# A token table kept as separate gathers for its lower parts, and a weight prologue in another order

## The chip, the cores and the metric

The kernel runs on one core of a Trainium2 chip. Its time is the device time of one execution in microseconds (us), the median of several runs. Engines are named as in the profile: PE (matrix products), DVE (vector), ACT (scalar with activation functions), POOL (GpSimd), SP (the queue that only issues DMAs).

## What is computed

16 sequences of 512 tokens go through three parts. Cut to its core, the reference is:

```python
h = tok(idx)                                 # 8192 x 1024: bias + 4 rows of a table, by the last 4 tokens
h = h + ssm(layernorm(h))                    # Win to 128, 4 layers of (gated long convolution, FFN 128-512-128), Wout to 1024
h = h + dense(layernorm(h))                  # 1024 x 1024, W + sum_e coeff_e scale_e B_e A_e, and a bias

def tok(idx):                                # vocab 1024, order 4
    for k in range(4): logits = logits + Wt[k][context[..., k]]     # Wt[k]: 1025 x 1024
```

## The kernel before, in words

Rows are handled as 64 tiles of 128 tokens; four tiles are a sequence. A tile's logits are built in a ring `G` of 16 slots of 1152 columns: 1024 token columns and 128 columns that hold the same row already multiplied by `Win` (its "projected" row). ACT fills a slot with the bias (`fill`, L554), then POOL adds to it, one after another, four gathered table rows (parts q = 0 to 3) with accumulating indirect DMAs (`gather`, L426). A part waits until the part before it has landed. `tokens(t, q)` adds the 1024 token columns from `tok_wt`, `projected(t, q)` the 128 columns from `ptab`, and `whole(t, q)` all 1152 in one DMA from a combined table. There are two such tables in DRAM, `comb_lo` (parts 0 and 1) and `comb_hi` (parts 2 and 3). Their token columns are copied from `tok_wt` by eight DMAs each on SP (`copy_rows`, L382 and L384; seven of 256 rows or, for the last of a part, 257 rows), their projected columns come from `rows_out` (L330 to L344). Tiles 16 to 23 are built before `comb_lo` exists and use `tokens` and `projected` for parts 0 and 1. From tile 24 on all parts are `whole`.

The program has nine rounds of eight steps. Round n takes two sequences through the four layers: in step k, one is in its convolution (`cx`, POOL's rotations L530 and L531, DVE's scans L1325, `back` L1331) and the other in its FFN (PE L819 to L821, ACT L679, PE L916). Beside them a step finishes one tile of the round before: `end_sum` (DVE L1299) adds the last projection to the ring's row, then come statistics, the turn of the normed tile (PE L722, DVE L1312) and 48 matmuls of the dense part (PE L898 to L900), and the result leaves in two DMAs (`out<-AR`, `out<-oh`). After `end_sum` the slot is filled again (`refill`, ACT L554). A hand-written table `GATHERS` says for every step which parts POOL gathers for the next round, in an early (E, before the rotations) and a late (T, after them) group:

```python
GATHERS[2] = [[(1, 1)], [(2, 0), (0, 3), (1, 2)]]          # L41: step k = 2, E group, T group: (tile of the round, part)
GATHERS[7] = [[(5, 3)], [(7, 0), (6, 2), (7, 1), (6, 3)]]
```

POOL runs its instructions in this order: the reciprocal roots of the step (`rstd`, L474 and L476: `rs_c` for the convolution, `rs_f` for the FFN, `rs_l` for the last norm), the E group, the two rotations, `rs_e`, the T group, `rs_i` for finished tiles. So a gather that waits for a landing holds all that stands behind it, the next step's `rs_c` first, and PE waits for what DVE norms with `rs_c` and `rs_f` (`z_conv`, `z_ffn`, both L1168).

Round 0 has no dense part and prepares the weights beside its eight steps: `table_half` (PE L773) multiplies 17 halves of the token table by `Win` as blocks of it arrive (`block_in`, L317; two SBUF places, so a block waits until the one two before is used), `lora` (L838) and DVE L1342 to L1352 build the dense weights, `largest_lora_b` and `largest_lora_a` (L1359 to L1377) find their scale, `direct` (L801) projects the sequences that have no `ptab` yet. `HALVES`, `BLOCKS` and `DIRECT` say which step takes which piece:

```python
HALVES = {0: ([], [], [0, 1, 2, 3]), 1: ([4, 5], [], [6, 7]), 2: ([8], [], [9, 10, 11]), 3: ([12], [], [13, 14, 15]), 4: ([16], [], [17])}
DIRECT = {(0, 5): [8, 9], (0, 6): [10, 11], (1, 0): [12, 13, 14, 15]}
```

SP issues in program order and waits in place: blocks 0 and 1, `w2`, blocks 2 to 7 with `rows_out` three behind, the remaining weights, the sixteen copies, and then, from the last step of round 1 on, the outputs. The outputs before that are issued by ACT (L629, L672).

## Time and profile before

| | us |
|---|---|
| median of 3 runs | 1760.53 (1760.13 to 1760.65) |
| profiled execution | 1756.18 |
| its span, first to last instruction | 1754.1 |
| PE busy, DVE busy, POOL busy in the span | 1544.7, 1346.3, 916.2 |

The granted clock of PE is 0.962 on average over the span. A round is read from one start of POOL's rotation in step 1 to the next round's (L530 at 386.24, 595.01 and 772.74 us). In the queue list of the page q0 carries POOL's gathers (146.82 MB, 46.7% of 16 engines' span) and q1 SP's and ACT's transfers (79.45 MB, 12.5%).

### The profile page before, as it was taken

The page shows a single profiled execution, that of the slowest core. Times are in us where ns is not written, and L with a number is a line of the kernel's source. Part 1 is how long each engine was busy: PE and PEld are TensorE (multiplying, and loading weights), DVE is VectorE, ACT ScalarE, POOL GpSimd, SP SyncE. Part 2 cuts the span into 40 slices and gives each one's busy share as a digit, 9 for nine tenths or more (in the row PEclk, how much of TensorE's full clock was granted, in tenths as well). Part 3 has the DMA queues.
Part 4 walks back from the last instruction along what each step waited for, and adds up shares of the span by engine and source line. Part 5 has one row for each costly group of instructions (what it writes and reads, how often), then busy time and mean ns, then how long its engine had stood idle before and what let it go on. Part 6 is the DMA issues. An engine that isn't in the chain of part 4 may idle for free.

```text
span 1754.1 us, 21484 instructions
## 1 busy us (share of the span) xinstructions
PE 1544.7 (88%) x7059; PEld 802.8 (46%) x7059; DVE 1346.3 (77%) x3224; ACT 532.9 (30%) x723; POOL 916.2 (52%) x957
## 2 busy tenths in 40 slices
PE   3478867779987799989998999899989998999999
PEld 2344434344443355445554454455544554455444
DVE  7536486858876788888888889788978897878453
ACT  3222232333322233323333333333333333232200
POOL 5724454338764576656674666466756664322100
PEclk9799988889999899999999999999999999999999
DMA  9987995447975476837783868377747773000011
GB/s 226 227 260 210 291 243 105 120 117 141 208 142 108 79 145 142 159 72 148 141 158 71 158 132 160 72 152 146 151 82 138 144 151 70 24 25 25 30 43 48
DMA packets 82421, 230.76 MB, mean 132 GB/s; under 512 B 8572, under 2 KB 19076, under 8 KB 81416
## 3 DMA queue, kind: packets, MB, share of 16 engines
q0 software_dynamic: 39168, 146.82, 46.7%
q1 hardware_dynamic: 41416, 79.45, 12.5%
q10 hardware_dynamic: 1728, 3.15, 0.5%
q8 instruction: 56, 0.92, 0.2%
q14 instruction: 53, 0.43, 0.1%
HBM read 191.63 MB, written 54.55 MB: 140 GB/s over the span
## 4 chain that ended last, share of the span: by engine, by line
PE 50%; DMA 16%; DVE 12%; POOL 11%; issue 7%; ACT 3%; SPq 0%; POOLq 0%; DVEq 0%; ACTq 0%
PE FO L898 8%; PE FO L899 8%; PE FO L900 8%; PE TF L916 8%; DMA G<-comb_hi,idx_hi 6%; POOL G L426 4%; DMA G<-tok_wt,idx_sb 2%; DMA G<-ptab,idx_sb 2%; DMA G<-tok_w 2%; PE FW L722 2%; PE TF L722 2%; DMA out<-AR 2%; PE TC L722 2%; ACT fg L679 2%; POOL rs_c L476 1%
## 5 line engine op out<-in xcount | busy, mean ns | idle before, releaser
L898 PE MATMUL FO<-we,ezT 128*128 128x512 f16 x1024 | 394.7, 385 | 0.0
L899 PE MATMUL FO<-we,ezT 128*128 128x512 f16 x1024 | 394.3, 385 | 0.0
L900 PE MATMUL FO<-we,ezT 128*128 128x512 f16 x1024 | 393.0, 384 | 0.0
L916 PE MATMUL TF<-fg,w 128*128 128x512 f32 x512 | 242.3, 596 | 0.0
L625 ACT ACTIVATE conv<-TC,par 128x512 f32<-128x512 f32 x64 | 49.8, 777 | 467.0 <-PE TC L722 467.0
L426 POOL DMA_INDIRECT G<-comb_hi,idx_hi x96 | 157.8, 1643 | 49.4 <-issue 25.8
L426 POOL DMA_INDIRECT G<-comb_lo,idx_sb x80 | 137.8, 1723 | 87.3 <-ACT G L554 36.1
L1325 DVE TENSOR_TENSOR_SCAN conv<-sm,conv 128x512 f32<-128x512 f32 x128 | 174.5, 1404 | 10.9 <-POOL conv L530 10.6
L426 POOL DMA_INDIRECT G<-tok_wt,idx_sb x80 | 131.1, 1639 | 75.6 <-DMA G<-tok_wt,idx_sb 42.9
L900 PEld LDWEIGHTS FO<-we,ezT 128*128 128x128 f16 x1024 | 101.5, 99 | 124.8 <-issue 6.9
L679 ACT ACTIVATE fg<-F1a,b1p,sm 128x512 f32<-128x512 f32 x128 | 99.4, 776 | 185.8 <-PE F1a L821 185.4
L899 PEld LDWEIGHTS FO<-we,ezT 128*128 128x128 f16 x1024 | 101.5, 99 | 105.1 <-issue 5.5
L898 PEld LDWEIGHTS FO<-we,ezT 128*128 128x128 f16 x1024 | 101.8, 99 | 103.3 <-issue 6.8
L474 POOL TENSOR_TENSOR ve_c<-mv_c,eps_t 128x4 f32<-128x4 f32 x64 | 14.5, 227 | 247.4 <-DVE mv_c L1163 247.1
L1312 DVE SCALAR_TENSOR_TENSOR ezT<-FW,ezT 128x1024 f16<-128x1024 f32 x64 | 78.0, 1219 | 76.9 <-ACT ezT L684 76.9
L722 PE MATMUL TC<-ident,conv 128*128 128x128 f32 x512 | 81.1, 283 | 56.7 <-DVE conv L1168 39.8
L916 PEld LDWEIGHTS TF<-fg,w 128*128 128x128 f32 x512 | 95.2, 192 | 74.8 <-issue 62.6
L474 POOL TENSOR_TENSOR ve_e<-mv_e,eps_t 128x1 f32<-128x1 f32 x64 | 30.8, 481 | 181.4 <-DVE mv_e L1163 179.7
L530 POOL TENSOR_TENSOR conv<-conv,cosT 128x512 f32<-128x512 f32 x64 | 92.9, 1452 | 55.0 <-ACT conv L625 55.0
L679 ACT ACTIVATE fg<-F1b,b1p,sm 128x512 f32<-128x512 f32 x128 | 99.0, 773 | 72.3 <-PE F1b L821 72.3
L722 PEld LDWEIGHTS TC<-ident,conv 128*128 128x128 f32 x512 | 63.8, 144 | 103.0 <-DVE conv L1168 46.6
L1299 DVE SCALAR_TENSOR_TENSOR AR<-FW,sm,G 128x1024 f32<-128x1024 f32 x64 | 82.2, 1284 | 22.4 <-DMA out<-AR 10.0
(234 smaller groups left out, 2928.3 us busy)
## 6 DMA issues: line engine op xcount, KB each, us to landing
out<-AR SPq DMA_DIRECT2D x58, 256.0 KB, 4.6
out<-oh SPq DMA_DIRECT2D x58, 256.0 KB, 3.2
we<-tok_w SPq DMA_DIRECT2D x8, 1024.0 KB, 16.3
G<-tok_w SPq DMA_DIRECT2D x8, 1024.0 KB, 15.3
comb_hi<-tok_wt SPq DMA_DIRECT2D x6, 1024.0 KB
comb_lo<-tok_wt SPq DMA_DIRECT2D x6, 1024.0 KB
...
comb_hi<-tok_wt SPq DMA_DIRECT2D x2, 1028.0 KB
```

Of the source, the lines that this page charges most:

```text
L426: nc.gpsimd.indirect_dma_start(dst, None, table, bass.IndirectOffsetOnAxis(ap=rows.bitcast(u32), axis=0), compute_op=ALU.add).then_inc(don ...
L530: nc.gpsimd.tensor_tensor(cxc, cx, cosT[:, L, :], ALU.mult).then_inc(c_rot, 1)
L625: nc.scalar.activation(cx, TC[:, :], ACT.Silu, bias=pcol("ln1_b", L), scale=pcol("ln1_w", L)).then_inc(c_x, 1)
L679: nc.scalar.activation(fg[:, c, :], F1[c % 2][:, :], ACT.Silu, bias=b1p[:, FC * Lf + c:FC * Lf + c + 1], scale=wds[:, 1:2]).then_inc(f_g, 1)
L722: last = nc.tensor.transpose(dst[:, P * t:P * t + P], src[:, P * t:P * t + P], ident[:, :])
L898: mm(FO[:, o], zh, we[:, v, 0, o], start=v == 0, stop=False)
L899: mm(FO[:, o], zh, we[:, v, 1, o], start=False, stop=False)
L900: last = mm(FO[:, o], zl, we[:, v, 0, o], start=False, stop=v == VC - 1)
L916: return mm(TF[:, :], w2[:, Lf, c, :], fg[:, c, :], start=c == 0, stop=c == FC - 1)
L1299: V.scalar_tensor_tensor(out=h2[k % 2], in0=FW[:, :], scalar=wds[:, 2:3], in1=G[:, tau % RING, 0:VOCAB], op0=ALU.mult, op1=ALU.add).then_i ...
L1312: V.scalar_tensor_tensor(out=ezT[k % 2][:, 1, :], in0=FW[:, :], scalar=ZUP, in1=ezT[k % 2][:, 0, :], op0=ALU.mult, op1=ALU.subtract).then_ ...
L1325: V.tensor_tensor_scan(dst, rb, src, u0[:, L:L + 1], ALU.mult, ALU.add).then_inc(c_scan, 1)
```

## The change

`comb_lo` goes, with its eight copies (L382), its projected rows and the 80 `whole` gathers from it. In its place parts 0 and 1 of every tile from 16 on are a `tokens` and a `projected` gather each; parts 2 and 3 stay `whole` from `comb_hi`. Outputs of round 2 are issued from ACT too. At step 0 of a round `rstd_f` stands ahead of the last T gather, and on DVE the statistics of the round's last tile (`tile_stats`) move from the end of step 0 to step 1, behind `z_ffn`. The rest is the prologue: `w1` is loaded into two ring slots, so that `w2` can be loaded first; blocks and halves are shifted; the first half of `ffn_wt` is loaded after block 7; the tokens of tiles 8 to 11 of round 0's table are gathered in steps 0 to 2 instead of 2 to 4; `largest_lora_b` is split over steps 3 and 4, `low_halves` and `scans` come ahead of the dense weights' sums, and two of the four `direct` tiles of (1, 0) move to (0, 7).

```diff
+APART = TILES
 EARLY_TOKENS = [
+    [[], [(0, 0), (1, 0), (0, 1), (1, 1), (2, 0), (3, 0)]],
+    [[(2, 1)], [(3, 1), (0, 2), (1, 2), (2, 2)]],
+    [[(3, 2)], [(0, 3), (1, 3), (2, 3), (3, 3)]],
     [[], []],
     [[], []],
-    [[(0, 0)], [(1, 0), (2, 0), (3, 0), (0, 1)]],
-    [[(1, 1)], [(2, 1), (3, 1), (0, 2), (1, 2)]],
-    [[(2, 2)], [(3, 2), (0, 3), (1, 3), (2, 3), (3, 3)]],
...
-STATS_FIRST = [[], [], [], [], [], [0, 1], [2, 3], [4, 5]]
-HALVES = {0: ([], [], [0, 1, 2, 3]), 1: ([4, 5], [], [6, 7]), 2: ([8], [], [9, 10, 11]), 3: ([12], [], [13, 14, 15]), 4: ([16], [], [17])}
-BLOCKS = {1: [2, 3], 2: [4, 5], 3: [6, 7], 4: [8]}
-DIRECT = {(0, 5): [8, 9], (0, 6): [10, 11], (1, 0): [12, 13, 14, 15]}
-COPY_ORDER = [(q, n) for q in (2, 3, 0, 1) for n in range(4)]
+STATS_FIRST = [[], [], [], [0, 1], [2, 3], [], [], [4, 5]]
+HALVES = {0: ([], [], [0, 1]), 1: ([2, 3, 4], [], [5, 6]), 2: ([7], [], [8, 9, 10]), 3: ([11], [], [12, 13, 14]), 4: ([15], [], [16, 17])}
+BLOCKS = {0: [0], 1: [1, 2], 2: [3, 4], 3: [5, 6], 4: [7, 8]}
+DIRECT = {(0, 5): [8, 9], (0, 6): [10, 11], (0, 7): [12, 13], (1, 0): [14, 15]}
+COPY_ORDER = [(q, n) for q in (2, 3) for n in range(4)]
...
-        w1f = w2[:, :, :, :].rearrange("p a b c -> p (a b c)")
+        w1f = G[:, 10:12, :].rearrange("p t c -> p (t c)")[:, 0:DEPTH * DFF]
...
             sp.wait_ge(s_g[STEPS - 1], 16)
+            sp.dma_start(w2[:, :, :, :], w2t).then_inc(s_w2, 16)
             block_in(0)
             block_in(1)
-            sp.wait_ge(s_lo, 1)
-            sp.dma_start(w2[:, :, :, :], w2t).then_inc(s_w2, 16)
...
-                if q < 2:
-                    sp.dma_start(comb_lo[rows, 0:VOCAB], tok_wt[rows, :]).then_inc(s_cw[q], 16)
-                else:
-                    sp.dma_start(comb_hi[rows.start - HALF:rows.stop - HALF, 0:VOCAB], tok_wt[rows, :]).then_inc(s_cw[q], 16)
+                sp.dma_start(comb_hi[rows.start - HALF:rows.stop - HALF, 0:VOCAB], tok_wt[rows, :]).then_inc(s_cw[q], 16)
...
-                        if part == T and r.n == 1:
+                        if part == T and r.n >= 1:
                             for t, q in r.gathers(k, E):
-                                if q < 2 and t >= 2 * STEPS:
+                                if q < 2 and 2 * STEPS <= t < APART:
                                     projected(t, q)
...
-                            if t < 3 * STEPS and q < 2:
+                            if r.ffn_first(k + 1) and k == 0 and part == T and (t, q) == r.gathers(k, T)[-1]:
+                                rstd("f", TPS, f_mv, f_ve, f_rs, STEPS * p + k)
+                            if t < APART and q < 2:
                                 tokens(t, q)
                                 if part == T:
                                     projected(t, q)
...
                     if r.ffn_first(k):
                         z_ffn()
+                        for t in r.stats_at(0)[-1:]:
+                            tile_stats(t)
...
-                    if r.n == 1 and k >= 2:
+                    if r.n in (1, 2) and tau >= 2:
                         act.wait_ge(e_out, 2 * (tau - 2) + 1)
                         nc.scalar.dma_start(out[bass.ds((tau - 2) * P, P), 0:HV], h2[k % 2][:, 0:HV]).then_inc(s_out[k % 2], 16)
...
-                            if k == 4:
-                                largest_lora_b()
+                            if k in (3, 4):
+                                largest_lora_b(4 - k)
```

How the rows of an engine move is shown at three places. First POOL in step 6 of round 2 and of every later round that gathers, from the E gather ahead of the rotations to `rs_c` of step 7. `G<-comb_lo` is `whole` of parts 0 and 1, `G<-tok_wt` is `tokens`, `G<-ptab` is `projected`. Before:

```order
L426 DMA G<-comb_lo,idx_sb 128x1152
L530 TENSOR_TENSOR conv<-conv,cosT 128x512
L531 TENSOR_TENSOR conv<-conv,sinT 128x512
L474 TENSOR_TENSOR ve_e<-mv_e,eps_t 128x1
L476 TENSOR_TENSOR rs_e<-ve_e,mhalf 128x1
L426 DMA G<-comb_lo,idx_sb 128x1152
L426 DMA G<-comb_hi,idx_hi 128x1152 x2
L426 DMA G<-comb_lo,idx_sb 128x1152
L474 TENSOR_TENSOR ve_i<-mv_i,eps_t 128x1
L476 TENSOR_TENSOR rs_i<-ve_i,mhalf 128x1
L474 TENSOR_TENSOR ve_c<-mv_c,eps_t 128x4
```

And with the change:

```order
L420 DMA G<-tok_wt,idx_sb 128x1024
L523 TENSOR_TENSOR conv<-conv,cosT 128x512
L524 TENSOR_TENSOR conv<-conv,sinT 128x512
L465 TENSOR_TENSOR ve_e<-mv_e,eps_t 128x1
L467 TENSOR_TENSOR rs_e<-ve_e,mhalf 128x1
L420 DMA G<-ptab,idx_sb 128x128
L420 DMA G<-tok_wt,idx_sb 128x1024
L420 DMA G<-ptab,idx_sb 128x128
L420 DMA G<-comb_hi,idx_hi 128x1152 x2
L420 DMA G<-tok_wt,idx_sb 128x1024
L420 DMA G<-ptab,idx_sb 128x128
```

Three more gathers stand between the rotations and the next `rs_c`; in steps 2 to 5 it is two more (the first `ptab` belongs to the E group's tile).

Second, SP at the copies. Before:

```order
L377 DMA AR<-lora_a 128x2048
L384 DMA comb_hi<-tok_wt 256x1024 x3
L384 DMA comb_hi<-tok_wt 257x1024
L384 DMA comb_hi<-tok_wt 256x1024 x3
L384 DMA comb_hi<-tok_wt 257x1024
L382 DMA comb_lo<-tok_wt 256x1024 x3
L382 DMA comb_lo<-tok_wt 257x1024
L382 DMA comb_lo<-tok_wt 256x1024 x3
L382 DMA comb_lo<-tok_wt 257x1024
L398 DMA out<-AR 128x512
```

And with the change:

```order
L374 DMA AR<-lora_a 128x2048
L378 DMA comb_hi<-tok_wt 256x1024 x3
L378 DMA comb_hi<-tok_wt 257x1024
L378 DMA comb_hi<-tok_wt 256x1024 x3
L378 DMA comb_hi<-tok_wt 257x1024
L392 DMA out<-AR 128x512
```

Eight copies are gone; two of 257 rows remain. SP's first output is now one of round 2's last step.

Third, DVE at the seam of two rounds, from the end of step 0 to the start of step 1. Before:

```order
L1312 SCALAR_TENSOR_TENSOR ezT<-FW,ezT 128x1024
L1177 BN_STATS st_i<-G 128x6 x2
L1181 BN_AGGR mv_i<-st_i 128x2
L1168 TENSOR_SCALAR fz<-hA,mv_f,rs_f 128x128 x4
L1262 SCALAR_TENSOR_TENSOR hB<-G,rs_i,bin_row 128x128 x4
```

And with the change:

```order
L1314 SCALAR_TENSOR_TENSOR ezT<-FW,ezT 128x1024
L1166 TENSOR_SCALAR fz<-hA,mv_f,rs_f 128x128 x4
L1175 BN_STATS st_i<-G 128x6 x2
L1179 BN_AGGR mv_i<-st_i 128x2
L1262 SCALAR_TENSOR_TENSOR hB<-G,rs_i,bin_row 128x128 x4
```

The norm for the FFN (`fz`) no longer stands behind the statistics of the last tile, which wait for that tile's last gather.

## Rows read from the trace of the kernel before

**Rows 1.** Page, part 1: engine, busy us, share of the span, instructions.

```profile
PE 1544.7 (88%) x7059; PEld 802.8 (46%) x7059; DVE 1346.3 (77%) x3224; ACT 532.9 (30%) x723; POOL 916.2 (52%) x957
```

**Rows 2.** Windows: us, busy time by engine, granted clock, DMA share, GB/s.

```profile
386.24:595.01 208.77, 176.38 (x793) 88.17 (x792) 157.14 (x373) 62.16 (x85) 136.79 (x132) 0.94 0.67 135
...
595.01:772.74 177.73, 167.98 (x792) 85.77 (x792) 154.92 (x373) 60.86 (x82) 111.60 (x117) 0.99 0.67 131
...
930.00:970.00 40.00, 34.44 (x159) 17.62 (x157) 31.16 (x88) 12.46 (x18) 22.39 (x26) 0.91 0.45 83
```

**Rows 3.** Chain of waits, 400 to 620 us: start us, us, what.

```profile
453.73 10.13 DMA G<-ptab,idx_sb
...
496.74 9.52 DMA G<-ptab,idx_sb
...
536.54 34.79 DMA out<-AR
```

**Rows 4.** DMA view, 322 to 366 us: rate in 40 slices.

```profile
GB/s 395 361 26 26 26 30 26 26 26 26 26 26 26 26 26 26 26 26 30 26 26 26 26 26 26 26 26 26 26 26 30 26 41 26 26 26 78 145 406 406
```

**Rows 5.** DMA issues, 425 to 500 us: KB each, us to landing.

```profile
comb_lo<-tok_wt SPq DMA_DIRECT2D x1, 1028.0 KB
...
G<-ptab,idx_sb POOLq DMA_INDIRECT x7, 10.7
```

**Rows 6.** DMA issues, 600 to 1440 us.

```profile
G<-comb_lo,idx_sb POOLq DMA_INDIRECT x77, 6.9
...
G<-comb_hi,idx_hi POOLq DMA_INDIRECT x77, 7.7
```

**Rows 7.** Tile ptab, 388 to 396 us: the one projected gather issued there.

```profile
DMA to landing us min/median/max: 6.9/6.9/6.9
```

**Rows 8.** Timeline of POOL, 470 to 491 us: start, us, instruction, idle before.

```profile
475.64 2.11 POOL L426 DMA_INDIRECT G<-ptab,idx_sb  x1 [0.19 <-issue]
...
482.01 1.55 POOL L426 DMA_INDIRECT G<-comb_hi,idx_hi  x1 [0.30 <-issue]
...
485.78 1.55 POOL L426 DMA_INDIRECT G<-comb_hi,idx_hi  x1 [2.21 <-DMA G<-ptab,idx_sb]
...
488.19 0.19 POOL L474 TENSOR_TENSOR ve_c<-mv_c,eps_t 128x4 f32<-128x4 f32 x1
```

**Rows 9.** Timeline of POOL, 842 to 975 us.

```profile
848.57 0.20 POOL L474 TENSOR_TENSOR ve_c<-mv_c,eps_t 128x4 f32<-128x4 f32 x1 [5.13 <-DVE mv_c L1163]
...
869.32 0.20 POOL L474 TENSOR_TENSOR ve_c<-mv_c,eps_t 128x4 f32<-128x4 f32 x1 [5.13 <-DVE mv_c L1163]
...
890.08 0.20 POOL L474 TENSOR_TENSOR ve_c<-mv_c,eps_t 128x4 f32<-128x4 f32 x1 [2.06 <-DVE mv_c L1163]
...
906.34 1.55 POOL L426 DMA_INDIRECT G<-comb_lo,idx_sb  x1 [3.74 <-DMA G<-comb_lo,idx_sb]
...
909.43 1.53 POOL L426 DMA_INDIRECT G<-comb_hi,idx_hi  x1 [1.54 <-DMA G<-comb_hi,idx_hi]
```

**Rows 10.** Timeline of DVE and PE, 938 to 942 us.

```profile
938.96 1.29 DVE L1177 BATCH_NORM_STATS2 st_i<-G 128x6 f32<-128x512 f32 x2 [2.52 <-DMA G<-comb_hi,idx_hi]
...
941.63 0.69 PE L722 MATMUL TF<-ident,fz 128*128 128x128 f32 x2 [2.97 <-DVE fz L1168]
```

**Rows 11.** Chain of waits, 60 to 370 us.

```profile
66.27 39.34 DMA G<-tok_w
...
161.41 23.29 DMA we<-tok_w
...
355.79 2.05 PE TC L801 x16
...
370.64 1.64 POOL G L426
```

**Rows 12.** Timeline of PE, 184 and 230 us.

```profile
184.84 6.16 PE L773 MATMUL FO<-we,ezT 128*128 128x512 f32 x8 [5.03 <-DMA we<-tok_w]
...
230.67 1.11 PE L722 MATMUL TC<-ident,conv 128*128 128x128 f32 x4 [8.38 <-DVE conv L1168]
```

More of the change, by code:

```diff
@@ L74, in program @@
 def program(nc, idx, tok_wt, tok_w, cols, tok_b, win, bin_, w1t, w2t, woutt, bout, ffn_wt, ffn_bias,
-            lora_a, lora_bt, out, ptab, comb_lo, comb_hi):
+            lora_a, lora_bt, out, ptab, comb_hi):
     f32, f16, bf16, i32 = mybir.dt.float32, mybir.dt.float16, mybir.dt.bfloat16, mybir.dt.int32
@@ L184, in program @@
         cm2, sm2 = S(108), S(112)
+        lmax = S(116, 2)
         def pcol(name, n=0, w=1):
@@ L358, in _ @@
                     sp.dma_start(lb[1], lora_bt[:, 1, :]).then_inc(s_lb, 16)
-                if b == 4:
-                    for v in range(0, VC // 2, 2):
-                        sp.dma_start(weff[:, v:v + 2, :], ffn_wt[:, v:v + 2, :]).then_inc(s_weff, 16)
+            for v in range(0, VC // 2, 2):
+                sp.dma_start(weff[:, v:v + 2, :], ffn_wt[:, v:v + 2, :]).then_inc(s_weff, 16)
             sp.wait_ge(s_turns, 2)
@@ L405, in _ @@
             sp.wait_ge(s_ptl, 16)
-            sp.wait_ge(s_cp[0], 16 * 7)
-            sp.wait_ge(s_cp[1], 16 * 4)
-            for q in range(ORDER):
+            sp.wait_ge(s_cp[0], 16 * 4)
+            sp.wait_ge(s_cp[1], 16 * 2)
+            for q in (2, 3):
                 sp.wait_ge(s_cw[q], 64)
@@ L451, in whole @@
                     pool.wait_ge(s_fill, t + 1)
[L452 removed]
+                for n in (2, 3):
                     pool.wait_ge(s_cw[n], 64)
[L454 to L457 removed]
+                pool.wait_ge(s_cp[0], 16 * 4)
+                pool.wait_ge(s_cp[1], 16 * 2)
+                if t < APART:
+                    pool.wait_ge(s_gp[t % STEPS], 32 * (t // STEPS - 1))
                 after(pool, s_g[t % STEPS], 64 * (t // STEPS) + 16 * q)
[L459 to L462 removed]
+                gather(G[:, t % RING, :], comb_hi, idx_hi[:, t, q - 2:q - 1], s_g[t % STEPS])
             nc.gpsimd.memset(t4, 0.5).then_inc(s_pl, 1)
@@ L540, in body @@
                     gathers(T)
-                    if r.ffn_first(k + 1) and k == 0:
+                    if r.ffn_first(k + 1) and k == 0 and not [t for t, q in r.gathers(k, T) if t >= 2 * STEPS]:
                         rstd("f", TPS, f_mv, f_ve, f_rs, STEPS * p + k)
@@ L563, in _ @@
             nc.scalar.activation(rad, mag, ACT.Tanh).then_inc(s_rad, 1)
-            for t in range(TPS, RING - TPS):
+            for t in range(TPS, 10):
                 fill(t)
@@ L582, in rows_copied @@
                     act.wait_ge(s_ptd[b % 2], 16 * (b // 2))
-                    act.wait_ge(s_cp[b % 2], 16 * (b // 2 + (2 if b in (6, 8) else 0)))
+                    after(act, s_cp[b % 2], {6: 32, 7: 16, 8: 48}.get(b, 0))
                 w = ROWS - 8 * 512
@@ L654, in last_high @@
                         act.wait_ge(l_zT, 2 * (p - 1) + k + 1)
+                        if r.n == 1 and k == 0:
+                            act.wait_ge(s_lad, VC)
                         if r.n >= 2:
@@ L1275, in body @@
                             stats_last()
+                        if r.first and k == 6:
+                            largest_found(2)
                         if layers:
@@ L1424, in body @@
                         end_low()
-                        for t in r.stats_at(k)[-1:]:
-                            tile_stats(t)
+                        if not r.layers:
+                            for t in r.stats_at(k)[-1:]:
+                                tile_stats(t)
                     else:
@@ L1439, in body @@
                             largest_known(2, dmax)
+                        if not r.ffn_first(k):
+                            low_halves(not (r.first and k == 1), True)
+                        if r.first and k == 6:
                             dense_scale()
@@ L1442, in body @@
                             lora_sum(i)
-                        if not r.ffn_first(k):
-                            low_halves(not (r.first and k == 1), True)
+                        if layers:
+                            scans()
                         for i in r.lora_early(k):
                             lora_low(i)
-                        if layers:
-                            scans()
                         if end:
@@ L1523 @@
     ptab = nc.dram_tensor("ptab", (ROWS, DIM), mybir.dt.float32, kind="Internal").ap()
-    comb_lo = nc.dram_tensor("comb_lo", (HALF, WIDE), mybir.dt.float32, kind="Internal").ap()
     comb_hi = nc.dram_tensor("comb_hi", (HALF, WIDE), mybir.dt.float32, kind="Internal").ap()
-    program(nc, *args, out, ptab, comb_lo, comb_hi)
+    program(nc, *args, out, ptab, comb_hi)
     r = run_bass_kernel_spmd(nc, [arrays], core_ids=[0])
```

72 lines of the change are left out of this document (32 added, 40 removed), and 4 rows, old and new, of the table EARLY_TOKENS.

## Prediction, made before the change was run

> **What bounds the kernel now.** I read the page first. PE is busy for 88% of the span and no other engine for over 77% [rows 1], so a gain has to come from stretches where PE waits. The windows of whole rounds show where these are: from step 1 to the next round's step 1 round 1 takes 208.77 us and round 2 177.73 us [rows 2], for the same 792 matmuls. So 31 us are lost in round 1 alone. In a steady stretch a step takes 20.75 us (869.32 less 848.57 [rows 9]), and eight steps would be 166; the other 12 us of round 2 lie at the seam of two rounds.
>
> The chain of waits of round 1 shows what its steps hang on: the landing of a projected gather, step after step, and then for 34.79 us an output that SP issued [rows 3]. In the DMA view the copies of 257 rows are seen alone: for most of 44 us the whole core moves 26 GB/s [rows 4]. One of them was still to be issued after 425 us, and in that stretch a projected gather landed after 10.7 us in the median [rows 5], where one issued at 392 us took 6.9 [rows 7] and the wide gathers of later rounds take 6.9 and 7.7 [rows 6]. The Trainium skill says the same of such a copy in DMA: Bandwidth & Descriptors, section "Why a DMA increments its semaphore by 16 and not by 1": an SP transfer is spread over the largest number up to 16 that divides its slowest dimension, and 257 leaves one engine; 26 GB/s agrees.
>
> **The change, part by part.** The sum is made against the profiled execution, span 1754.1 us, 1756.18 us with what lies around it; the median of the runs is 1760.53, 4.35 more, which I add at the end.
>
> (1) Round 1 without the lower table's copies. The slow copy that is issued after 425 us [rows 5] is one of `comb_lo`'s and goes, and so do the copies that SP's first output queues behind. Round 1 already gathers its tiles in six pieces, so its order of work on POOL hardly changes. What it loses against round 2 is 208.77 less 177.73, **31.0 us** [rows 2], and I take all of it. Ends: 20, if the remaining `comb_hi` copy of 257 rows, one whole step of it at 26 GB/s [rows 4], reaches into the round and leaves half of the eight steps' waits of about 2.2 us [rows 8]; and 33, if the outputs, now on ACT throughout, also free the DMAs a little.
>
> (2) Six gathers in place of four in rounds 2 to 6. One gather holds POOL for 1.55 to 2.11 us, and 0.30 to issue [rows 8], so I take 1.9. In steps 2 to 5 two more are 3.8 us, and POOL waits 5.13 us for DVE ahead of `rs_c` [rows 9]: nothing, while the landings are in time. That is decided by part 2 of a tile, issued 8.2 us after its second projected part started (482.01 + 1.55 - 475.64 and the 0.3 of an issue [rows 8]); a landing of 6.9 [rows 7] leaves 1.3. If that cover went, each us over 8.2, less the 1.3 that POOL would still have, would be a us a step. In step 6 three more are 5.7 us against 2.06 idle ahead of `rs_c` [rows 9] and 1.7 of waiting inside the step: about 2.0 us late, of which PE feels 1.9. In step 7 two more stand in the places where POOL now waits 3.74 and 1.54 us for landings [rows 9], so nearly nothing is added; in step 1 of the next round one projected gather stands ahead of the chain, 1.9 us.
>
> (3) The seam. PE waits 2.97 us for `fz`, which stands behind the statistics of the last tile, and these wait 2.52 us for its last gather [rows 10]. Behind it PE runs at a granted clock of 0.91 in the mean of 930 to 970 [rows 2]; the idle time ahead is what it followed. With `fz` moved ahead the 2.97 goes; what is late next is the sequence start (`i_rs`, L1262), which still needs that tile, so I count 3.2 us back, with the clock: the same statistics are now in step 1, and add no work. (2) and (3) together: 1.9 + 1.9 - 3.2 = +0.6 us a round, for six rounds (1 to 6) **+4 us**. Ends: -2 a round, if step 6's lateness is absorbed, to +4, if it is not and the seam keeps its wait: -12 to +24.
>
> (4) The prologue, in four terms. Step 0 waits for the last half of block 1, a load of 39.34 us [rows 11]; with two halves in step 0 in place of four it waits for block 0, about 8 us earlier less 1 MB of `w2` ahead of it at some 220 GB/s (4.7 us): -3. Step 3 waits for a block whose load took 23.29 us [rows 11], behind `ffn_wt` and behind rows for `comb_lo`; PE idles 5.03 there [rows 12], and ACT and SP lose about 2.5 more on the same queue; both go: -7.5. In step 5 PE idles 8.38 us [rows 12] while DVE finds the largest weight; half of it moves to a step with room, I count -5. At step 0 of round 1, two of four direct tiles move to step 7 (a tile's products alone are 2.05 us [rows 11]), and cost there what they save here; but `rs_f` no longer stands behind the gather at 370.64 [rows 11], which had waited for ACT's refill: -5. Together **-20.5 us**. Ends: -10, if step 0 gains nothing (1 MB more ahead, early gathers beside it) and step 5's work shows elsewhere; -28, if step 5's idle time goes whole and the refill's wait of round 1 too. The tokens that now come in steps 0 to 2 move no more bytes, they move earlier; I cost them at nothing, because they are done beside loads, and at up to 4 us if they delay block 0, which is in the first end.
>
> Sum: 1754.1 - 31.0 + 4 - 20.5 = 1706.6 us of span, 1708.7 with what lies around it, 1713 with the 4.35 us by which the median stands above the profiled execution.
>
> **The rivals.** (a) *A six-piece order is slow by itself.* If projected gathers land after 9 to 10 us for the number of DMAs in flight and not for the copies, all rounds to 6 run at round 1's pace. Two chain steps lie 43.01 us apart (453.73 to 496.74 [rows 3]), 21.5 us a step in place of 20.75; for six steps 4.5 us, at the three steps of the seam 2.5 us each of later landing: 12 us a round, 60 for rounds 2 to 6; and of round 1's 31 only about 10, the late output's, come back. 1754.1 - 10 + 60 - 20.5 = 1783.6, or 1790: slower. The point from which it decides is a landing of 8.2 us. For it: rounds 2 to 6 would have q0 as full as round 1 (DMA share 0.67 in both [rows 2]). Against: 6.9 at 392 us in the same round [rows 7], with the same order but ahead of the last slow copy.
>
> (b) *The remaining slow copies.* The two of `comb_hi` stay, 43 us each, and now the projected rows are awaited a little earlier. If the second reaches past the start of round 1's gathers, (1) gives 20 and the prologue 10: 1754.1 - 20 - 10 + 4 = 1728, or 1734. For it: the slow stretch ends at 366 [rows 4], only 20 us ahead of round 1's window [rows 2]. Against: the loads ahead of it get fewer.
>
> (c) *More than I count.* The seam gives back more than step 6 takes, -2 a round, and the prologue 25: 1754.1 - 31 - 12 - 25 = 1686, or 1692.
>
> (d) *The prologue is bound by its bytes.* Then blocks and weights only change places, (4) is 0 to +5, and step 6 costs 4 a round: 1754.1 - 25 + 24 + 3 = 1756, or 1762, no change. Against: the idle times of rows 12 are waits behind named transfers.
>
> **How the numbers follow.** The forecast has a chance of 0.58, (b) 0.16, (c) 0.14, (d) 0.05, (a) 0.07. A measurement of this kernel can tell about 0.2% from no change, 3.5 us. Forecast, (b) and (c) are faster, and one in five of (d): faster 0.89; same 0.04; slower 0.07. The predicted time is the forecast's, 1713 us. The range takes in (b) with its bounds and most of (c): 1685 to 1744; (a) and (d) are left out, and the far side of (c).
>
> **What would show it.** Right for (1): no output or copy in the chain of round 1, projected landings under 8 us, and a round 1 within 3 us of round 2. Right for (2): POOL's idle time ahead of `rs_c` near 1.3 to 1.5 in steps 2 to 5, none in step 6. Right for (3): PE's wait for `fz` at the seam under 1 us. Right for (4): the rotation of step 1 of round 1 at about 366 us in place of 386.24. The prediction is wrong if rounds 2 to 6 take over 182 us, if projected landings stay at 9 us or more without a slow copy beside them, or if that first mark is past 376.

## The result and the profile after

The changed kernel takes 1769.67 us in the median of 10 runs (1764.54 to 1775.26), the kernel before 1760.33 in the runs beside it. The ratio is 1.0061 with a 95% interval of 1.0043 to 1.0080: slower by 0.6%, a small step but clear of the noise, where 1713 us was forecast. The profiled execution took 1764.54 us, the least of the ten, with a span of 1762.6; below it is set against before's span of 1754.1, also among the least of its runs. The windows and steps below are those of one profiled execution of each kernel; where that one lies far from its kernel's median, the text says so.

The page, and the windows of round 1 and the two rounds after it, each from step 1 to the next round's step 1, as in [rows 1] and [rows 2] of before:

```profile
PE 1549.5 (88%) x7059; PEld 801.0 (45%) x7059; DVE 1342.2 (76%) x3224; ACT 533.7 (30%) x724; POOL 1034.3 (59%) x1037
```

```profile
380.66:569.46 188.80, 174.27 (x792) 87.74 (x792) 154.92 (x373) 61.45 (x83) 136.04 (x133) 0.95 0.65 122
569.63:753.94 184.31, 169.16 (x792) 85.91 (x792) 154.98 (x373) 61.41 (x83) 136.32 (x134) 0.98 0.68 126
753.94:938.00 184.06, 168.65 (x792) 85.82 (x792) 155.00 (x373) 61.48 (x83) 135.85 (x134) 0.99 0.68 126
```

The first number of a row is the length. Round 1 came down from 208.8 to 188.8, but rounds 2 and 3 went up from 177.7 to 184.3 and from 179.0 to 184.1, with the same PE work and 24 us more of POOL. By POOL's first rotation of each step 1 (L530 before, L523 now) the 8.5 us of the span divide like this:

| stretch | before | after | difference | forecast |
|---|---|---|---|---|
| start to step 1 of round 1 | 386.2 | 380.7 | -5.5 | -20.5 |
| round 1 | 208.8 | 188.8 | -20.0 | -30.4 |
| rounds 2 to 5, mean of one | 178.4 | 184.3 | +5.9 | +0.6 |
| round 6 | 176.8 | 187.3 | +10.5 | +0.6 |
| step 1 of round 7 to the end | 268.5 | 268.5 | 0.0 | 0 |

So four terms failed: the prologue gained a quarter of what I counted, round 1 gained two thirds, six-piece rounds cost ten times what I counted, and round 6 has 4.6 us more that I had no term for. The landings were not the reason. In the DMA view of the later rounds, beside [rows 6]:

```profile
G<-ptab,idx_sb POOLq DMA_INDIRECT x75, 4.6
G<-comb_hi,idx_hi POOLq DMA_INDIRECT x75, 7.1
G<-tok_wt,idx_sb POOLq DMA_INDIRECT x74, 6.3
```

A projected gather lands after 4.6 us, far inside the 8.2 at which I had put the turn to the slow rival (a), and in round 1 (390 to 480 us) after 4.5.

What the rounds wait for stands on POOL's timeline. In step 1, behind the refill by ACT, first before:

```profile
962.07 1.63 POOL L426 DMA_INDIRECT G<-comb_lo,idx_sb  x1 [5.22 <-ACT G L554]
964.00 1.55 POOL L426 DMA_INDIRECT G<-comb_hi,idx_hi  x1 [0.30 <-issue]
...
965.87 1.03 POOL L476 TENSOR_TENSOR rs_c<-ve_c,mhalf 128x4 f32<-128x4 f32 x1
```

and with the change:

```profile
949.08 1.56 POOL L420 DMA_INDIRECT G<-tok_wt,idx_sb  x1 [3.59 <-ACT G L547]
950.94 1.55 POOL L420 DMA_INDIRECT G<-ptab,idx_sb  x1 [0.30 <-issue]
952.80 1.55 POOL L420 DMA_INDIRECT G<-comb_hi,idx_hi  x1 [0.30 <-issue]
...
954.67 1.03 POOL L467 TENSOR_TENSOR rs_c<-ve_c,mhalf 128x4 f32<-128x4 f32 x1
```

```profile
955.74 1.11 DVE L1166 TENSOR_SCALAR conv<-hA,mv_c,rs_c 128x128 f32<-128x128 f32 x4 [2.24 <-POOL rs_c L467]
956.90 0.66 PE L717 MATMUL TC<-ident,conv 128*128 128x128 f32 x4 [2.04 <-DVE conv L1166]
```

Three gathers in place of two stand between the refilled slot and `rs_c`, and DVE waits 2.24 us for it, and PE 2.04 us for DVE. In steps 5 and 6:

```profile
1037.48 0.20 POOL L465 TENSOR_TENSOR ve_c<-mv_c,eps_t 128x4 f32<-128x4 f32 x1 [1.56 <-DVE mv_c L1161]
...
1056.10 1.54 POOL L420 DMA_INDIRECT G<-tok_wt,idx_sb  x1 [0.30 <-issue]
1057.94 1.54 POOL L420 DMA_INDIRECT G<-ptab,idx_sb  x1 [0.30 <-issue]
...
1060.35 0.19 POOL L465 TENSOR_TENSOR ve_c<-mv_c,eps_t 128x4 f32<-128x4 f32 x1
...
1063.27 1.62 POOL L420 DMA_INDIRECT G<-comb_hi,idx_hi  x1 [0.38 <-issue]
```

At the end of step 5 there are 1.56 us of idle time left ahead of `rs_c` (1037.48), where 1.3 to 1.5 had been forecast. At the end of step 6 there is none, and `ve_c` comes 22.9 us after the last one (1060.35), not 20.75.

### The profile page after: what moved, and what is told of

It is laid out like the page before. It is cut to its first block, busy times and chain, and to the rows that moved or that the text cites. A ratio compares the mean times of both kernels' runs of the same rounds, so it can differ in the third digit from the quotient of the medians.

```text
span 1762.6 us, 21613 instructions
## 1 busy us (share of the span) xinstructions
PE 1549.5 (88%) x7059; PEld 801.0 (45%) x7059; DVE 1342.2 (76%) x3224; ACT 533.7 (30%) x724; POOL 1034.3 (59%) x1037
## 4 chain that ended last, share of the span: by engine, by line
PE 52%; POOL 16%; DVE 12%; DMA 9%; issue 7%; ACT 4%; POOLq 0%; DVEq 0%; SPq 0%; ACTq 0%
PE TF L911 8%; PE FO L893 8%; PE FO L894 8%; POOL G L420 8%; PE FO L895 8%; DMA we<-tok_w 3%; DMA G<-comb_hi,idx_hi 3%; PE FW L717 2%; DMA G<-tok_wt,idx_sb 2%; PE TC L717 2%; PE TF L717 2%; PE FO L768 2%; POOL rs_c L467 2%; ACT fg L674 2%; POOL rs_f L467 1%
## 5 line engine op out<-in xcount | busy, mean ns | idle before, releaser
L893 PE MATMUL FO<-we,ezT 128*128 128x512 f16 x1024 | 390.3, 381 | 0.0
L894 PE MATMUL FO<-we,ezT 128*128 128x512 f16 x1024 | 390.0, 381 | 0.0
L895 PE MATMUL FO<-we,ezT 128*128 128x512 f16 x1024 | 389.8, 381 | 0.0
L420 POOL DMA_INDIRECT G<-tok_wt,idx_sb x160 | 260.1, 1625 | 114.7 <-DMA G<-tok_wt,idx_sb 57.2
L911 PE MATMUL TF<-fg,w 128*128 128x512 f32 x512 | 247.7, 606 | 0.7 <-ACT fg L674 0.7
L420 POOL DMA_INDIRECT G<-ptab,idx_sb x96 | 172.2, 1794 | 25.9 <-issue 25.9
L1327 DVE TENSOR_TENSOR_SCAN conv<-sm,conv 128x512 f32<-128x512 f32 x128 | 169.4, 1365 | 10.9 <-POOL conv L523 10.6
L420 POOL DMA_INDIRECT G<-comb_hi,idx_hi x96 | 152.9, 1593 | 36.3 <-issue 29.3
L465 POOL TENSOR_TENSOR ve_e<-mv_e,eps_t 128x1 f32<-128x1 f32 x64 | 20.3, 317 | 180.2 <-DVE mv_e L1161 178.2
L523 POOL TENSOR_TENSOR conv<-conv,cosT 128x512 f32<-128x512 f32 x64 | 93.4, 1459 | 48.6 <-ACT conv L618 48.5
L679 ACT ACTIVATE ezT<-FW 128x1024 f16<-128x1024 f32 x64 | 65.5, 1023 | 100.9 <-PE FW L717 96.9
```

Of the source, the lines that this page charges most:

```text
L420: nc.gpsimd.indirect_dma_start(dst, None, table, bass.IndirectOffsetOnAxis(ap=rows.bitcast(u32), axis=0), compute_op=ALU.add).then_inc(don ...
L523: nc.gpsimd.tensor_tensor(cxc, cx, cosT[:, L, :], ALU.mult).then_inc(c_rot, 1)
L679: nc.scalar.activation(ezT[k % 2][:, 0, :], FW[:, :], ACT.Copy, scale=ZUP).then_inc(e_zh, 1)
L893: mm(FO[:, o], zh, we[:, v, 0, o], start=v == 0, stop=False)
L894: mm(FO[:, o], zh, we[:, v, 1, o], start=False, stop=False)
L895: last = mm(FO[:, o], zl, we[:, v, 0, o], start=False, stop=v == VC - 1)
```

## The experiments

Twelve kernels ran, in three groups. "First mark" is the rotation of step 1 of round 1. The length of a step is the time from its rotation on POOL to the next step's.

### Group 1: which part does what

**Before, with the copies of 257 rows cut.** Of the sixteen copies four have 257 rows, the last of each part.

```diff
-COPY_ORDER = [(q, n) for q in (2, 3, 0, 1) for n in range(4)]
+COPY_ORDER = [(q, n) for q in (2, 3, 0, 1) for n in range(5)]
-    rows = slice(... 256 * n + 256 if n < 3 else VOCAB + 1)
+    rows = slice(... min(256 * n + 256, VOCAB + 1))
```

> The kernel before, with each copy of 257 rows cut into 256 rows and 1 row; nothing else. Theory 1 (round 1 loses its 31 us to the slow copies of 257 rows): the round from 386 to 595 us falls from 208.8 to 180 to 190, projected gathers land in under 8.2 us, rounds 2 to 6 stay at 177 to 179; the time is 1735 to 1742 us. Rival (the waits of round 1 come from six gathers a step, whatever else runs): round 1 stays within 4 us of 208.8, projected landings stay at 9 to 11 us, the time stays within 5 us of before.

Measured: 1738.02 us, ratio 0.9884 (0.9867 to 0.9901). The windows of rounds 1 and 2, and the landing of projected gathers in the stretch of [rows 5]:

```profile
388.40:573.70 185.30, 170.56 (x793) 86.18 (x792) 155.25 (x373) 61.78 (x84) 134.48 (x132) 0.98 0.68 124
573.70:753.10 179.40, 168.31 (x792) 85.60 (x792) 155.71 (x373) 61.36 (x83) 111.51 (x118) 0.99 0.67 129
```

```profile
DMA to landing us min/median/max: 3.8/4.3/5.4
```

Round 1 falls by 23.5 us, from 208.8 to 185.3, and the landing from 10.7 to 4.3. It was the copies of 257 rows that held the gathers, and the late output too: one row apart from the other 256 is all it takes. The 6 us by which round 1 still exceeds round 2 lie in steps 2, 6 and 7 and the next step 0, where six pieces cost their time in the runs below.

**Before, with six pieces everywhere.** The table, its copies, rows and wide gathers go, as in the change; prologue, outputs and seam stay.

```diff
+APART = TILES
...
-                            if t < 3 * STEPS and q < 2:
+                            if t < APART and q < 2:
                                 tokens(t, q)
```

> The kernel before, with the lower table gone and all parts 0 and 1 as two gathers, but prologue, outputs and seam as before. Theory 1 (the change loses in rounds 2 to 6 because POOL has two to three more gathers ahead of the next step's rs_c in steps 1, 6 and 7): rounds 2 to 6 at 183 to 187 us in place of 177 to 179, round 1 at 186 to 192, the first mark (rotation of step 1 of round 1) within 5 us of 386; the time is 1768 to 1780 us, above before. Rival (the loss comes from the seam's new order or from outputs on ACT): rounds 2 to 6 stay at 177 to 180, the time is 1735 to 1745.

Measured: 1771.68 us, ratio 1.0069 (1.0046 to 1.0093). Rounds 1 and 2:

```profile
387.40:573.53 186.13, 171.19 (x791) 86.30 (x792) 154.88 (x373) 60.57 (x82) 136.21 (x133) 0.97 0.68 123
573.53:761.33 187.80, 172.81 (x793) 87.05 (x792) 154.80 (x373) 61.24 (x83) 136.04 (x133) 0.96 0.68 124
```

Round 1 gains 22.6 us, and each of rounds 2 to 6 pays: 187.8, 189.6, 185.7, 187.9 and 185.4, a mean of 187.3 against 178.1, or 9.2 a round. This execution took 1776.64 us, 5.0 above its kernel's median (the runs lie between 1763.53 and 1782.94), and the one of before 3.3 below its own; brought to the two medians it is some 7.5 a round. This part of the change alone makes the kernel as slow as the whole change does. PE at the seam waits longer for `fz` than the 2.97 us of [rows 10]:

```profile
941.38 1.11 PE L716 MATMUL TF<-ident,fz 128*128 128x128 f32 x4 [3.82 <-DVE fz L1162]
```

**The change with the lower table back.** Everything else is the changed kernel.

```diff
-APART = TILES
+APART = 3 * STEPS
```

> The changed kernel with the lower table back for tiles 24 and up (its copies and wide gathers as before), so that prologue, outputs and seam are those of the change. Theory 1: rounds 2 to 6 at 176 to 179 us, round 1 at 200 to 210 (the slow copies are back), first mark 378 to 383; the time is 1750 to 1758. Rival (the seam's order or ACT's outputs cost the rounds their 6 us): rounds 2 to 6 at 183 or more, the time over 1780.

Measured: 1764.62 us, ratio 1.0029 (1.0018 to 1.0041), 7 us above the upper end that I gave. Rounds 2 to 5 take 178.8 to 180.0, so seam and outputs cost them a us at most and gain nothing; round 1 is at 210.3 with the slow copies back; the first mark is 381.9. But round 6 takes 182.9 in place of 176.8, and its last part, step 0 of round 7, 36.6 us in place of 31.7. In this run all outputs of round 1 are on ACT and land within 9 us, where [rows 3] had one that took 34.79, and the round is as slow as ever: the late output was not what it lost its time to.

**The same, copies cut.** The edit is that of the first run.

> The same with each copy of 257 rows cut into 256 and 1. Theory 1: as e3, but round 1 at 178 to 190: the time is 1728 to 1738, the fastest of the four and below both kernels. Rival (round 1's waits are not the slow copies'): within 5 us of e3.

Measured: 1741.23 us, ratio 0.9898 (0.9882 to 0.9915). Round 1 is 188.0, rounds 2 to 5 are 178.8 to 179.6, as expected; step 0 of round 7 again takes 37.2 and puts the time 3 us over what I gave. It stays behind the first run: the prologue's 5 us are lost in round 1 and in round 7.

The 4.6 us of round 6 stand on POOL in step 0 of round 7, after and before:

```profile
1474.81 0.20 POOL L465 TENSOR_TENSOR ve_f<-mv_f,eps_t 128x4 f32<-128x4 f32 x1 [3.38 <-DVE mv_f L1161]
...
1476.29 1.65 POOL L420 DMA_INDIRECT G<-comb_hi,idx_hi  x1 [0.18 <-issue]
...
1485.34 0.19 POOL L465 TENSOR_TENSOR ve_i<-mv_i,eps_t 128x1 f32<-128x1 f32 x1 [6.52 <-DVE mv_i L1179]
```

```profile
1467.96 2.11 POOL L426 DMA_INDIRECT G<-comb_hi,idx_hi  x1 [0.22 <-issue]
1471.87 0.19 POOL L474 TENSOR_TENSOR ve_f<-mv_f,eps_t 128x4 f32<-128x4 f32 x1 [1.80 <-DVE mv_f L1163]
...
1476.72 0.21 POOL L474 TENSOR_TENSOR ve_i<-mv_i,eps_t 128x1 f32<-128x1 f32 x1 [2.74 <-DVE mv_i L1181]
```

The new place of `rs_f` is ahead of the last T gather of step 0, which in rounds 1 to 6 is one of tile 0. Round 7 gathers no tile 0; there the last T gather is part 3 of tile 63, which the next sequence is waiting for. It now stands behind `ve_f`, which waits 3.38 us for DVE, and is issued 18.8 us after the step's rotation (1457.52) in place of 14.1 (1453.85).

### Group 2: step 1, the seam, and the prologue

**The change, step 1 relieved, round 7 mended.**

```diff
-    [[(0, 1)], [(1, 0), (0, 2)]],
-    [[(1, 1)], [(2, 0), (0, 3), (1, 2)]],
-    [[(2, 1)], [(3, 0), (1, 3), (2, 2)]],
+    [[(0, 1)], [(1, 0)]],
+    [[(1, 1)], [(2, 0), (0, 2), (1, 2)]],
+    [[(2, 1)], [(3, 0), (0, 3), (1, 3), (2, 2)]],
...
-    ... (t, q) == r.gathers(k, T)[-1]:
+    ... (t, q) == r.gathers(k, T)[-1] and p < ROUNDS - 1:
```

The statistics of tile 0 move from step 3 to 4.

> The changed kernel with two small edits in places that don't touch: part 2 of tile 0 is gathered in step 2 instead of 1, its part 3 in step 3 and its statistics in step 4 (so step 1 has one gather fewer ahead of rs_c, step 3 one more); and in round 7 rs_f stands behind the last gather again. Theory 1 (what a round loses in steps 1 to 2 is one gather's time on POOL ahead of rs_c, and steps 2 to 5 have room): steps 1 and 2 together 42.2 us in place of 40.4 before and of the change's 42.2 now fall to 40 to 41, steps 3 and 4 stay at 20.8; the round of 184.5 falls to 182 to 183. Step 0 of round 7 falls from 36.5 to 31.5 to 33. In all 1769.7 less 12 to 17: 1753 to 1758 us. Rival (landings, not POOL's instructions, set step 1): steps 1 and 2 stay at 42; then only round 7's 4 us are saved, 1765.

Measured: 1752.46 us, ratio 0.9968 (0.9954 to 0.9982): 17 less than the change, and a little faster than before. Steps 1 and 2 of round 2 take 19.2 and 20.9 us (the change 20.5 and 21.7, before 19.2 and 20.0), steps 3 and 4 stay at 20.8, step 0 of round 7 is back at 31.8. Step 1's loss was POOL's time for gathers ahead of `rs_c`. In the other rounds steps 1 and 2 are 39.3 to 40.6 together, against 41.2 to 42.2 in the change; before has 39.2 to 39.5 there in rounds 2 to 6, not the 40.4 that I set as before's. The rounds as wholes are not at 182 to 183 in this execution: 183.7, 185.7, 184.8, 183.2 and 180.7, because steps 6 and 7 vary, 24.3 and 25.6 us in round 3; the last run below bears on what they vary with. So the two profiled executions show round 1 5.2 us shorter, rounds 2 to 5 as long as in the change (whose profiled execution was the least of ten), and round 6 6.6 shorter, 4.7 of them in step 0 of round 7. The medians of ten runs each are 17 apart; that the 12 us beyond round 7 are 2 in each of six rounds fits the steps, but is not shown by whole rounds.

**Lower table, copies cut, old seam.**

```diff
-                            if r.ffn_first(k + 1) and k == 0 and part == T and (t, q) == r.gathers(k, T)[-1]:
-                                rstd("f", TPS, f_mv, f_ve, f_rs, STEPS * p + k)
...
                         z_ffn()
-                        for t in r.stats_at(0)[-1:]:
-                            tile_stats(t)
```

> The run before last of the first four (lower table back, copies cut, prologue of the change) with the seam as before: rs_f behind the last gather, the last tile's statistics at the end of step 0. Theory 1: step 0 of round 7 falls from 37.2 to 31.5 to 33, rounds 2 to 5 stay within 1 us (the seam's order is worth nothing there: the chain goes through the last landing and i_rs): 1734 to 1738 us. Rival (the seam's order gains 3 us a round, as I forecast): rounds 2 to 5 rise to 182 and the time to 1748.

Measured: 1732.78 us, ratio 0.9840 (0.9822 to 0.9858), somewhat under what I gave. Step 0 of round 7 fell to 34.1 with a shorter step 1 behind it (17.6 in place of 21.8); rounds 2 to 5 are 178.2 to 180.6. In rounds with wide rows the seam's new order is worth nothing. In one and the same step 0 (of round 4) PE waits for `fz` with the old order, and with the new one (the run before this) for the norm of the convolution:

```profile
919.09 0.66 PE L724 MATMUL TF<-ident,fz 128*128 128x128 f32 x4 [2.89 <-DVE fz L1173]
```

```profile
925.57 0.66 PE L726 MATMUL TC<-ident,conv 128*128 128x128 f32 x4 [2.44 <-DVE conv L1175]
```

In the change it is the same. What became of the 2.97 us that PE waited for `fz` [rows 10] shows on PE at the same seam:

```profile
934.16 0.66 PE L717 MATMUL TC<-ident,conv 128*128 128x128 f32 x4 [2.80 <-DVE conv L1166]
...
938.67 0.70 PE L717 MATMUL TC<-ident,lzn 128*128 128x128 f32 x4 [2.55 <-ACT lzn L642]
```

The wait for `fz` is gone, as forecast, and in its place PE waits 2.80 us for the norm of the convolution, which goes through the last tile's last landing, its statistics, `rs_i` and `rs_c`, and 2.55 for the last norm: step 0 takes 33.2 us as before.

**The run with the old seam, early tokens where they were.** The first five rows of `EARLY_TOKENS`, and `STATS_FIRST`, are those of before.

> The same as the run with the old seam, and the early tokens of tiles 8 to 11 (and their statistics) in steps 2 to 4 as before, blocks and halves as in the change. Theory 1 (the lead of step 0 is lost in step 2 because a block's load is issued later, as its place is used later): step 2 of round 0 stays above 31 us. Theory 2 (it is lost because the early tokens crowd the DMAs): step 2 falls to 26 to 28, and the first mark by some 5 us, to 378. Time 1730 to 1742.

Measured: 1731.13 us, ratio 0.9837 (0.9820 to 0.9853), the lowest median of the study, though not clear of the run before it. Step 2 of round 0 falls from 31.7 to 26.4, so theory 2 holds there. But step 4 rises from 23.8 to 30.7 and step 5 from 32.0 to 34.7, and the first mark is 385.9, not 378, and 2.4 later than with the tokens in steps 0 to 2: the gathers cost their time wherever they stand.

**The run with the old seam, halves where they were.** `HALVES` and `BLOCKS` of before, early tokens of the change.

> The same as the run with the old seam, and the halves and blocks in the steps of before (four halves in step 0), early tokens as in the change. Theory 1: step 0 rises to 68 to 72 us and step 2 falls to 24 to 28; the first mark comes out within 3 us of 383.6. Theory 2: step 0 rises the same and step 2 stays above 31; the first mark goes to 389 or later. Time 1734 to 1745.

Measured: 1741.83 us, ratio 0.9900 (0.9874 to 0.9926). Step 0 of round 0 rises to 77.0, step 2 stays at 35.2, the first mark is 392.0: theory 2, and more than its size. With early tokens in steps 0 to 2, four halves in step 0 are 8.5 us worse than two.

### Group 3: what holds the prologue, and what holds steps 6 and 7

**Thin tokens, in the change and in the kernel before.** The 32 early gathers of tiles 8 to 15 move 128 columns each in place of 1024; 14.7 MB of table rows are left out of the sum.

```diff
-    gather(G[:, t % RING, 0:VOCAB], tok_wt, idx_sb[:, t, q:q + 1], s_g[t % STEPS])
+    if STEPS <= t < 2 * STEPS:
+        gather(G[:, t % RING, 0:P], tok_wt.rearrange("r (a c) -> (r a) c", c=P), idx_sb[:, t, q:q + 1], s_g[t % STEPS])
+    else:
+        gather(G[:, t % RING, 0:VOCAB], tok_wt, idx_sb[:, t, q:q + 1], s_g[t % STEPS])
```

> The changed kernel, with the 32 early token gathers of tiles 8 to 15 moving 128 columns instead of 1024: it leaves 14.7 MB of table rows out, so its output isn't the reference's. Theory A (the prologue is held by the bytes of its loads and gathers, so that moving them earlier or later changes little): the first mark falls from 381 to 340 to 360 us. Theory B (it is held by the order of work on POOL, PE and DVE): the first mark stays above 370. After it, rounds stay as they were.

> The same edit on the kernel before. Theory A: the first mark falls from 386 to 345 to 365. Theory B: it stays above 375.

Measured: 1761.23 us, ratio 1.0005 (0.9987 to 1.0024), first mark 369.7; and 1732.01 us, ratio 0.9839 (0.9814 to 0.9864), first mark 378.4. Neither theory as a whole: the marks fall by 11 and 8 us, not by 20 or more, and not by nothing; theory B's bound holds in the kernel before (378.4 over 375) and is missed by 0.3 in the change. In the change 9.7 of the 11 lie in step 2, which falls from 33.0 to 23.3 us; steps 3 to 7 keep their lengths to a tenth or two (23.3, 23.8, 32.0, 35.0, 32.8). The window of steps 1 to 2 in the change, and with thin tokens:

```profile
135.00:190.00 55.00, 46.76 (x140) 22.25 (x139) 28.50 (x76) 10.80 (x17) 25.90 (x23) 0.92 0.99 277
```

```profile
135.00:190.00 55.00, 53.87 (x178) 26.48 (x177) 35.68 (x85) 15.56 (x24) 26.32 (x22) 0.99 0.76 240
```

The last two numbers are the DMA share and GB/s, the one ahead of them PE's granted clock. With all tokens the DMAs are busy for 99% and PE for 46.8 of 55 us; PE waits there for a block (and in step 5, last row, for DVE):

```profile
161.01 5.31 PE L768 MATMUL FO<-G,ezT 128*128 128x512 f32 x8 [5.86 <-DMA G<-tok_w]
...
233.74 1.12 PE L717 MATMUL TC<-ident,conv 128*128 128x128 f32 x4 [6.98 <-DVE conv L1166]
```

With thin tokens the share is 0.76 and PE is busy for 53.9.

In the second run round 1 gained 20 us as well (188.5), which I had not expected. The reason is in its trace. With fewer bytes ahead of them and beside them the copies are issued earlier (the first at 219.2 in place of 236.3 us, the last at 371.0 in place of 455.2), and the slow ones are over by 484 us, where step 6 of the round begins; in the kernel before SP's queue (q1; ACT's is q10) carries them up to some 570. Round 1 cut at the start of step 6, before and with thin tokens:

```profile
386.24:492.80 106.56, 98.79 (x467) 50.11 (x467) 90.27 (x210) 36.99 (x50) 82.75 (x76) 1.00 0.80 167
492.80:595.01 102.21, 77.59 (x328) 38.06 (x326) 66.87 (x164) 25.17 (x36) 54.04 (x56) 0.88 0.52 102
```

```profile
378.39:484.50 106.11, 98.20 (x463) 49.92 (x464) 89.89 (x209) 36.57 (x48) 82.64 (x77) 1.00 0.75 140
484.50:566.86 82.36, 73.28 (x332) 36.12 (x329) 66.02 (x165) 25.21 (x36) 53.13 (x57) 0.96 0.62 114
```

Projected gathers landed after 9.7 us in the median from 375 to 480 us of the thin run, and after 5.5 from 480 to 560; in the kernel before it is still 9.5 from 490 to 570. With the copies cut the two stretches take 103.5 and 81.8. So steps 1 to 5 lose only 3 us to the late landings, and steps 6 and 7 and the next step 0 lose the other 20.

**The fastest run, with step 1 relieved.** The table edit of group 2 in the kernel with early tokens where they were.

> The fastest run so far (lower table back, copies cut, prologue of the change with the early tokens where they were, old seam), and the table of gathers with step 1 relieved as in the run on step 1. Theory 1: round 1, which gathers six pieces, loses 2 us (186 to 184); rounds 2 to 6, where a step has one gather fewer, gain 0 to 1.5 us each, since PE is at its pace there: 1722 to 1730 us. Rival (part 3 of tile 0 in step 3 costs what step 1 gains): 1730 to 1734.

Measured: 1731.92 us, ratio 0.9834 (0.9812 to 0.9856), the same as without, as the rival had it. Round 1 falls from 186.2 to 182.1; rounds 2 to 6 don't gain (179.5 and 179.6 for the first two), part of it is lost in step 5 (21.7 and 21.1 us).

**The change, with the last two tiles of a round wide.** Step 1 is relieved and round 7 mended as above, and the copies are cut.

```diff
+def apart(t):
+    return t < 3 * STEPS or t % STEPS < 6
```

> The changed kernel with the lower table kept for the last two tiles of every round alone (tiles 6 and 7, gathered in steps 5 to 7), its copies cut; step 1 relieved and round 7 mended as in the run on step 1. Theory 1 (steps 6 and 7 lose their 1.3 and 1.7 us to the extra gathers of these two tiles): steps 6 and 7 fall to 20.8 and 22.6 to 23, steps 1 and 2 stay at 39.5 to 40.5, rounds 2 to 5 take 179 to 180.5; the time is 1728 to 1736 us. Rival (these steps are slow for the number of DMAs in flight): steps 6 and 7 stay at 22 and 24.4.

Measured: 1743.92 us, ratio 0.9912 (0.9884 to 0.9939), 8 us above the upper end of what I gave; rounds 2 to 5 take 180.5 to 183.1. Theory 1 holds in part. Step 6 falls to 20.8 to 21.1 in rounds 2, 4, 5 and 6, but is 22.1 in round 3; step 7 stays at 23.8 to 24.7, though it has the gathers of before. On POOL in round 3:

```profile
859.09 1.54 POOL L428 DMA_INDIRECT G<-comb_hi,idx_hi  x1 [0.30 <-issue]
862.54 1.54 POOL L428 DMA_INDIRECT G<-comb_lo,idx_sb  x1 [1.90 <-DMA G<-comb_lo,idx_sb]
...
864.93 0.19 POOL L476 TENSOR_TENSOR ve_c<-mv_c,eps_t 128x4 f32<-128x4 f32 x1
...
870.18 1.62 POOL L428 DMA_INDIRECT G<-comb_hi,idx_hi  x1 [2.71 <-issue]
```

The projected gather of part 1 of tile 5 stands first in the step's T group, and part 2 of tile 5 comes three gathers later (859.09). The wide gather of its part 3, which belongs to step 7 and is ordered ahead of the rotations, waits for that landing (10.0 us after its issue), 2.71 us up to 870.18, and with it the rotations wait. So in this round steps 6 and 7 lose not only POOL's time but the start of a chain of two landings. In the change itself the same gather had 0.38 us of waiting (1063.27 above), and no run changes this chain alone: that it is what makes steps 6 and 7 vary is a reading, not shown.

## Why the prediction was wrong, point by point

**(1) Round 1.** The mechanism was right and is shown: with the slow copies cut, and nothing else, the round loses 23.5 us. The 31.0 was mis-sized: I took the whole distance to round 2, but 6 of it (185.3 against 179.4 in the first run) are the price of six pieces, which round 1 paid before and still pays. Nor is the loss spread over the round: 3 of the 23.5 us lie in steps 1 to 5 and 20 in steps 6 and 7 and the next step 0. With 188.8 the change keeps 20.0 of the 31.0. That this is my lower end is luck: I gave it for a `comb_hi` copy that reaches into the round, and the last slow copy ends at 380.7 us, where the round begins.

**(2) and (3), six pieces and the seam.** Together I had +0.6 a round, and rounds 2 to 5 measured +5.9. This is what decided the sign. By steps, in rounds 2 to 6:

- Steps 3 to 5 were right, 20.8 us as before: POOL's idle time hides two gathers there.
- Step 1, with step 2 into which its lateness runs, cost 2.8 against 1.9 (42.2 together, before 39.2 to 39.5); relieving it gave 2 back in these two steps.
- Step 6 cost 1.3 against 1.9, and step 7 1.8 against nothing. "Two more stand in the places where POOL now waits" left out that a later issue of part 2 delays part 3, and that one of these parts stands ahead of the rotations; the last run speaks for this, but step 7 did not come back with wide rows, and what holds it stays open.
- Step 0 came out as before where I had -3.2. The 2.97 us of waiting for `fz` went, as forecast, but PE then waits 2.80 us for the norm of the convolution, which goes through the same last landing. I had named that wait as what is late next and still counted the gain.

What the new seam is worth by itself depends on the rounds. In rounds of wide rows it is worth nothing (178.8 to 179.6 against 178.2 to 180.6). In six-piece rounds the T group of step 0 has two gathers for part 0 of tile 0, ahead of `rs_f` with the old order, and PE waits 3.82 us for `fz`; there the profiled executions differ by 3.4 us in rounds 3 to 5 (189.6, 185.7, 187.9 with the old order, 184.1, 185.5, 183.3 with the new). But these two executions lie 5 us above and 5 below their kernels' medians, and the medians are 2 us apart; with the other stretches as profiled that leaves 0.9 us a round.

**Round 7.** I read the move of `rs_f` "ahead of the last T gather" in the rounds that have tile 0 and did not ask which gather is last in the round that has none. Steps 0 and 1 of round 7 take 56.6 us together in the change and 51.8 before: 4.8. With the guard they take 52.7 and 52.1 in two runs.

**(4) The prologue.** -5.5 in place of -20.5. By steps of round 0:

| step | before | change | difference | forecast | change, thin tokens |
|---|---|---|---|---|---|
| start to step 1 | 139.8 | 134.2 | -5.6 | -3 | 133.5 |
| 1 | 17.4 | 21.4 | +4.0 | 0 | 20.8 |
| 2 | 26.3 | 33.0 | +6.7 | 0 | 23.3 |
| 3 | 28.1 | 23.3 | -4.8 | -7.5 | 23.3 |
| 4 | 21.1 | 23.8 | +2.7 | 0 | 23.8 |
| 5 | 33.8 | 32.0 | -1.8 | -5 | 32.0 |
| 6 | 40.4 | 35.0 | -5.4 | 0 | 35.0 |
| 7 | 29.2 | 32.8 | +3.5 | -5 with the next row | 32.8 |
| 0 of round 1 | 50.1 | 45.2 | -4.9 | see above | 45.2 |

The steps that became shorter gave 22.5 us in all; those that became longer took 17.0 back, and beyond an even exchange of two direct tiles I had counted nothing for them. This is the step that failed: I priced the steps that work leaves, and not the ones that it goes to. Block 0 landed at 97.7 us as worked out, and step 0 gave 5.6. But the two halves that left step 0 went to steps 1 and 4, one each, and neither hid it: they take 4.0 and 2.7 us more. A half is 3.6 us of PE where its block is already there:

```profile
142.36 3.60 PE L768 MATMUL FO<-we,ezT 128*128 128x512 f32 x8
```

So against the kernel before the lead of step 0 is mostly a shift of work; two halves fewer there are worth 8.5 us only beside the early tokens, which stretch a step 0 of four halves to 77.0. Step 3 gave 4.8 of the 7.5; thin tokens alone bring the kernel before to the same 23.3 there, so it is open whether the weights' new order or the early tokens' did it. Step 5 gave 1.8, since DVE still holds PE there for 6.98 us in place of 8.38. Step 6, for which I had no term, gave 5.4; there the scale of the dense weights no longer stands ahead of the FFN's low halves, but no run takes that alone. Step 7 with the two direct tiles took 3.5 more and step 0 of round 1 gave 4.9: 1.4 in place of 5.

The largest loss is step 2. "I cost them at nothing, because they are done beside loads" is wrong there: without the early tokens' bytes the step takes 23.3 us in place of 33.0. But their bytes cost 7.9 us in the kernel before too, and with the old seam the first mark is 2.4 us later when they stand in steps 2 to 4. With thin tokens in both kernels the new prologue is 8.7 us ahead (369.7 against 378.4), still far from 20.5: the early tokens explain some 3 of the 15 missing us. Most of the rest is the work that moved to steps 1, 4 and 7. Of rival (d) that much was true, that bytes hold step 2; that all the prologue is held by its bytes was not, since 14.7 MB less gave 11 us.

Rival (a), the slower one, was wrong in its cause, a projected landing over 8.2 us, though it had the sign. Its count of the late output, 10 us of round 1, was wrong as well: with all outputs on ACT and the slow copies back the round takes 210.3.
